# Attention over 4,096 rows on one core: the last eviction and store of projected queries, and the first weight casts, are placed ahead of the second unit's exchange issues

**Profiler page.** One profiled execution on the slowest core, in us unless ns is written; L12 is line 12 of the kernel. 1 busy time (PEld: TensorE's weight loads), 2 busy tenths in 40 slices (PEclk: granted clock), 3 DMA queues, 4 the chain that ended last, 5 costly groups with the idle time before them and its releaser, 6 DMA issues.

```text
span 726.0 us, 14700 instructions
## 1 busy us (share of the span) xinstructions
PE 693.0 (95%) x4799; PEld 473.2 (65%) x4799; DVE 602.9 (83%) x1282; ACT 437.0 (60%) x732; POOL 432.1 (60%) x436
## 2 busy tenths in 40 slices
PE   5688997899999999999999999999999999999988
PEld 4455554566766766666666666666676676766766
DVE  4889776789797879888888979797898888897896
ACT  4799562665756565665656565656566565656530
POOL 1879602565556647483756565573847575655667
PEclk9899999999999999999999999999999999999999
DMA  8298587798988988897989898787869798878473
GB/s 283 108 288 228 146 209 219 212 250 232 254 234 212 228 246 233 225 257 199 267 223 254 227 253 216 222 230 230 242 193 291 202 253 232 251 216 228 122 179 81
DMA packets 93244, 161.06 MB, mean 222 GB/s; under 512 B 20976, under 2 KB 41840, under 8 KB 93168
## 3 DMA queue, kind: packets, MB, share of 16 engines
q1 hardware_dynamic: 68432, 126.41, 62.7%
q10 hardware_dynamic: 24736, 33.72, 18.1%
HBM read 80.35 MB, written 8.39 MB: 122 GB/s over the span
## 4 chain that ended last, share of the span: by engine, by line
PE 67%; SPq 8%; DVE 8%; DMA 7%; issue 4%; POOL 3%; ACT 2%; ACTq 1%; DVEq 0%; POOLq 0%
PE bank L1443 37%; PE bank L1504 30%; SPq L420 5%; DMA g_pair<-g_scratch 2%; DMA out_y<-xy 2%; DVE rows L1128 2%; DMA rows<-in_x 1%; SPq L409 1%; DVE rows L1101 1%; DMA v_sb<-xT 1%; ACTq L789 1%; DVE top L1137 1%; SPq L372 1%; SPq L391 1%; POOL wT L625 1%
## 5 line engine op out<-in xcount | busy, mean ns | idle before, releaser
L625 POOL TENSOR_TENSOR wT<-xT,wT 128x512 f16<-128x512 f32 x233 | 268.4, 1163 | 213.5 <-ACT wT L807 210.4
L1443 PE MATMUL bank<-v_sb,wT 128*128 128x256 f16 x2796 | 343.6, 273 | 5.8 <-ACT wT L807 3.7
L1504 PE MATMUL bank<-top,a_op 128*128 128x512 f16 x1344 | 330.8, 379 | 5.0 <-DVE chunk_max L1101 2.3
L1443 PEld LDWEIGHTS bank<-v_sb,wT 128*128 128x128 f16 x2796 | 272.6, 98 | 88.7 <-ACT wT L807 4.7
L807 ACT CAST wT<-xT 128x512 f16<-128x512 f32 x233 | 139.7, 611 | 131.4 <-PE bank L1443 77.0
L1504 PEld LDWEIGHTS bank<-top,a_op 128*128 128x128 f16 x1344 | 130.4, 98 | 115.7 <-DVE chunk_max L1101 3.6
L778 ACT ACTIVATE rows<-rows,exp_bias,exp_scale 128x1024 f32<-128x1024 f32 x128 | 158.7, 1240 | 62.2 <-issue 28.4
L1101 DVE CUSTOM_DVE_ANT_0 rows<-bank,rows 128x512 f32<-128x512 f32 x256 | 173.3, 679 | 11.1 <-PE bank L1504 2.7
L1128 DVE STREAM_TRANSPOSE rows<-rows 128x1024 f32<-128x1024 f32 x128 | 158.2, 1238 | 9.1 <-ACT rows L778 9.1
L1086 DVE SCALAR_TENSOR_TENSOR rows<-rows,adj_scale,bank 128x512 f32<-128x512 f32 x64 | 47.6, 744 | 41.4 <-PE bank L1504 41.3
L1079 DVE SCALAR_TENSOR_TENSOR rows<-rows,adj_scale,bank 128x512 f32<-128x512 f32 x64 | 47.4, 741 | 23.6 <-PE bank L1504 20.6
(11 more groups left out here) (115 smaller groups left out, 478.1 us busy)
## 6 DMA issues: line engine op xcount, KB each, us to landing
rows<-in_adj SPq DMA_DIRECT2D x128, 512.0 KB, 5.8
xT<-rows SPq DMA_DIRECT2D x488, 64.0 KB, 2.9
xT<-rows ACTq DMA_DIRECT2D x488, 64.0 KB, 3.5
rows<-in_x SPq DMA_DIRECT2D x8, 512.0 KB, 5.6
xy<-in_x SPq DMA_DIRECT2D x32, 128.0 KB, 6.5
g_scratch<-xT SPq DMA_DIRECT2D x16, 256.0 KB, 3.6
g_pair<-g_scratch SPq DMA_DIRECT2D x15, 256.0 KB, 4.4
out_y<-xy SPq DMA_DIRECT2D x30, 128.0 KB, 5.5
```

The lines of the kernel that those rows point to most:

```text
L625: nc.gpsimd.tensor_tensor(split_piece(m, 1), exchanged(m), split_piece(m, 0), ALU.subtract).then_inc(split_lo, 1)
L1443: return nc.tensor.matmul(out_ap, stationary, moving, start=first, stop=last)
L1504: last = nc.tensor.matmul(ps[:], s, mv, start=first and k == 0, stop=k == 2, skip_group_check=True)
```

**Old kernel.**

| | us |
|---|---|
| median of 3 runs (lowest, highest) | 727.15 (724.83, 727.99) |
| span of the profiled execution | 726.0 |
| TensorE busy in the span | 693.0 |
| VectorE busy in the span | 602.9 |
| ScalarE busy in the span | 437.0 |
| GpSimd busy in the span | 432.1 |

**Reference program.**

```python
h = jnp.maximum(_layernorm(x, axis=-1), 0.0)
q = h @ Wq.T + bq
k = h @ Wk.T + bk
v = h @ Wv.T + bv
scale = 1.0 / jnp.sqrt(jnp.asarray(q.shape[-1], q.dtype))
a = q @ k.T * scale + adj + adj
attn = jax.nn.softmax(a, axis=-1)
return x + attn @ v          # x: 4096 x 256, adj: 4096 x 4096, float32
```

**Patch.** In SyncE's order, the store of query group 7 moves from behind to ahead of its exchange issues of unit 1. In ScalarE's order, the first two of its exchange issues of unit 1 move behind the second eviction of group 7, the casts of pieces 0 and 1 and the adjacency scaling of period 6. The casts of pieces 0 to 4 waited for all low keys, all key sums, all query projections and all value projections; now piece 0 waits for the low keys and the key sums, and piece 4 for the projections.

```diff
@@ SyncE
             move_v(7)
             store_g(6)
             refill(0, 1)
+            store_g(7)
             exchange_a(1)
-            store_g(7)
             refill(1, 0)
             exchange_a(2)
             refill(1, 1)
@@ ScalarE, high(m)
-                if m < PIECES:
-
+                if m == 0:
                     all_low_keys(act)
                     act.wait_ge(t_made, 4 * QUADS)
+                if m == PIECES - 1:
                     act.wait_ge(g_projected, DC * GROUPS)
                     act.wait_ge(v_projected, V_UNITS)
@@ ScalarE
             exponential(2, 1)
             evict_g(7, 0)
             scale_adj(5)
-            exchange_b(1, 0, 0)
             evict_g(7, 1)
             high(0)
             scale_adj(6)
             high(1)
+            exchange_b(1, 0, 0)
             exchange_b(1, 0, 2)
             exchange_b(1, 1, 0)
             exchange_b(1, 1, 2)
```

**Effect.** Run time went down by 0.78%.

| | before | after |
|---|---|---|
| median, 4 runs each (lowest, highest), us | 726.62 (724.83, 727.99) | 721.20 (720.62, 721.87) |
| ratio, 95% interval | | 0.9922 (0.9900 to 0.9943) |
| span of the profiled execution, us | 726.0 | 718.9 |

The whole change and the kernel before were timed again in a later series: 723.10 us (12 runs) against 726.60 us (21 runs), ratio 0.9967 (0.9948 to 0.9985). The kernel is faster in both comparisons, by 5.4 and by 3.5 us between the medians, and the two intervals do not meet. The ratios are worked out from the single runs, so they are not exactly those of the medians: 0.9967 stands for 2.4 us. One of the 25 runs of the kernel before that stand beside the first experiments was a slow one (1042.89 us, granted clock 0.653) and is left out of the ratios.

What follows compares the result with a forecast made beforehand. The prediction took TensorE, busy 127.51 of 128.00 us from 172 to 300 us, to pace the kernel. From 727.15 us, less 4.0 us for the earlier cast, plus 0.3 us for store traffic: 723.4 us, range 721.0 to 726.8.

Steps and rivals of the forecast that it cites:

- The held cast: Third weight piece: ScalarE's cast waits for the late query store and third exchange; TensorE's 3.49 us gap closes.
- The gain is kept to the end: TensorE, busy 127.51 of 128.00 us from 172 to 300 us, paces the rest; time won earlier reaches the end.
- The eviction ahead of the issues: ScalarE's last query eviction moves from 112.97 to near 108 us, letting SyncE store near 110 us.
- The sum of 4.0 less 0.3 us: Whole kernel: 4.0 us won by the earlier third cast, less 0.3 us for the store's traffic, from 727.15 us.
- The 4.0 us: Third cast on ScalarE directly follows the exponential, about 4.0 us earlier; the later exponential moves by the same amount.
- the term of 3.7 us: Net gain ahead of TensorE's full stretch: 4.0 us from the earlier cast less 0.3 us of store traffic.
- the 0.3 us for the store's traffic: The store's transfer, now ahead of the exchanges, costs some tenths, entered as 0.3 us.
- The way to a slower end: Store's 3.07 us transfer in a full queue stalls ScalarE's exchange issues, delaying the cast: 730.5 us; slower given 0.06.

Runs made afterwards that it cites:

- the first experiments: Against the kernel before: only SyncE's store moved ahead, ratio 0.9961; only ScalarE's new order, 0.9996; whole change with casts 0 and 1 and scaling put back, 0.9957.
- ScalarE's part alone: Kernel after with SyncE's store of query group 7 put back behind its exchange issues of unit 1; 726.30 us against 726.37 us before, ratio 0.9996.

**Why the prediction was right in its mechanism and off in its size.**

The main cause of the gain is the place of one store on SyncE's queue. With only this store moved ahead of SyncE's exchange issues of the second unit the kernel took 723.07 us, with the whole change 723.10 us, and 726.60 us before, on one chip; with ScalarE's new order alone it took 726.30 us against 726.37 us.

**The held cast (held).** The prediction said that the third unit's exchange waits until the last store of projected queries has landed, and that ScalarE's cast and TensorE's weighing wait behind it. The store moved from 118.68 to 109.99 us, ScalarE's idle time ahead of the cast went from 4.05 to 0.21 us, and TensorE's gap of 3.49 us went to none. With the store left late, and all the rest changed, the gap was there again, at 3.73 us.

**The gain is kept to the end (held).** TensorE was busy 127.51 of 128.00 us from 172 to 300 us before and after alike. After the first comparison, four series of runs with the store early had medians 2.6 to 3.5 us below that of the kernel before beside them, which is near the 3.4 us that the changed stretch itself was shorter on average (below).

**The eviction ahead of the issues (not needed).** The prediction let the early eviction on ScalarE and the early store on SyncE open the gap together, and did not ask which of them counts. With the store moved alone, ScalarE's eviction stayed late (111.74 us), SyncE waited for it and issued the store at 112.45 us, and still nothing waited for the store when the exponential at 117.73 us opened the way to the next exchange. The eight exchange issues on ScalarE's queue were the later of the two. Nor did the early casts count: with them back behind the first issues, the first cast was 1.64 us ahead of its weighing, and the kernel took 723.74 us. The lighter wait of the first cast was idle as well: in the profile after, the cast at 109.65 us was released by the first unit's exchange, and not by the query projections, whose last eviction had begun at 107.12 us.

**The sum of 4.0 less 0.3 us (mis-sized: here the prediction failed).** The 4.0 us were ScalarE's idle time ahead of the cast, and the prediction held ScalarE's exchange issues ahead of it to end near 118.65 us, as in the kernel before. They ended at 117.15 us, so the cast came 5.33 us earlier (118.75 against 124.08 us). Of the 1.50 us between the two ends, 1.31 us stood in the start of the issues (110.39 against 111.70 us) and 0.19 us in their length (6.76 against 6.95 us). In the kernel before they started behind the landing of the last values at 111.61 us, in the kernel after behind that of the first unit's exchange at 109.58 us and the first cast; both transfers were issued ahead of every changed instruction, so this part of the shift is not shown to be the change's. On TensorE the sum left out what stood behind the gap: with the 3.49 us three smaller waits for casts and low parts went, 0.60 us together. From the first weighing to the end of the gaps TensorE took 23.49 us before and 18.95 us after, so the term of 3.7 us measured 4.54 us. No run shows the 0.3 us for the store's traffic: SyncE's eight exchange issues took 6.70 us with the store ahead of them and 6.95 us without.

Over eight profiles, three with the late store took 23.49, 21.97 and 23.56 us for that stretch, and five with the early store 18.95, 19.52, 19.55, 20.29 and 19.86 us; the means differ by 23.01 - 19.63 = 3.4 us. The size of the gain thus differs between executions: ScalarE's eight issues took from 5.98 to 7.21 us in these profiles, and in a second profile of the kernel before, where they ended at 116.86 us and the store was issued at 116.59 us, the gap was 1.96 us and not 3.49 us. That 3.4 us lie near the 3.7 us of the forecast is in part luck, since the forecast came from a single profile and left the smaller waits out.

**The time and its range (too narrow).** Forecast were 723.4 us and at the least 721.0 us. The first comparison lies at that edge: the median was 721.20 us, and 0.9922 of the 726.62 us before is 720.95 us. The repeat, at 723.10 us, lies next to the forecast, though by its ratio the gain was 2.4 us. The first two spans differ by 7.1 us: 0.98 us ahead of the first weighing, 4.54 us in the stretch of the change, and 1.58 us behind it. The 0.98 us stood ahead of every changed instruction. Behind the stretch the order of the work is the same, and there the whole change took 585.3 us in one profile and 589.4 us in a second, the kernel before 586.9 and 586.0 us; of the 4.1 us between the two profiles of the whole change, 2.9 us are waits of TensorE for VectorE and GpSimd. That such shifts favoured the first four timed runs is only argued. Why the two comparisons give ratios whose intervals do not meet stays open; the store's move alone gave 0.9961 and 0.9965 on two chips.

**The way to a slower end (did not happen).** The store's transfer was to sit ahead of the exchanges and delay ScalarE's issues past the old cast; its 730.5 us were named without a sum. With the store early, the cast came at 118.75 to 120.69 us in all five profiles; with the store late it came at 122.84 us or later.

**What to carry to other kernels.**

Where a buffer must be stored before it can be refilled, look at what stands ahead of the store on its queue; it is worth asking of each queue which instruction stands behind a wait that it does not need. Before the same is done on a second engine, ask which of the two waits ends last: here the store could be issued at 112.45 us and not at 109.99 us at no cost that the times show, since eight issues on another queue ended later still. And a gain of half a per cent that a single profile gives should be forecast with the spread between executions in it: the very gap that was to be closed was 3.49 us in one profile and 1.96 us in another.

**What the runs showed of the hardware that was not expected.**

The issue of 16 exchange DMAs on two queues took times that vary: the last four on ScalarE's queue took 2.78 us in one profile of the kernel before and 3.73 us in the other, though the instructions were the same.

The clock that TensorE was granted after the gap also varied (in the windows below it is the third number from the end, 1.00 for full speed). In the first profile of the kernel before the granted clock stayed at 1.00 (2.4 GHz) through a gap of 3.49 us:

```profile
123.00:124.00 1.00, 0.00 (x0) 0.00 (x0) 0.00 (x0) 0.00 (x0) 0.00 (x0) 1.00 0.63 205
124.00:126.00 2.00, 1.06 (x9) 0.72 (x10) 0.00 (x0) 1.07 (x2) 1.16 (x1) 1.00 0.79 190
```

With ScalarE's part alone, a gap of 3.73 us, the windows read:

```profile
124.00:125.00 1.00, 0.00 (x0) 0.00 (x0) 0.00 (x0) 0.00 (x0) 0.00 (x0) 0.75 0.68 264
...
128.00:130.00 2.00, 2.00 (x8) 0.99 (x7) 0.00 (x0) 1.42 (x2) 0.35 (x1) 0.50 0.84 200
130.00:131.00 1.00, 1.00 (x7) 0.69 (x6) 0.52 (x1) 1.00 (x4) 0.00 (x0) 0.50 0.89 164
131.00:132.00 1.00, 1.00 (x8) 0.76 (x7) 1.00 (x2) 0.47 (x1) 0.97 (x1) 0.83 0.80 295
```

There the clock fell to 0.50 (1.2 GHz) inside the gap and stayed there until 131 us and some tenths. In the second profile of the kernel before the gap was only 1.96 us and ended at 123.52 us; the granted clock was 0.87 in the window from 123 to 124 us and 0.50 in the next three. The Trainium skill, on its page "TensorE: Matmul & The Clock Gate", section "Part 1: The HAM clock gate (the "warmup" mystery)", says that the array runs at 1.2 GHz when it has been idle and that activity releases it to 2.4 GHz; two of these three gaps agree (0.50 of the granted clock after them), the third, at 1.00 throughout, does not show it. In both profiles of the whole change no such fall stands in this stretch. Part of what a closed gap gives back can so be clock, but here no cost of the fall shows in the stretch from the first weighing to the end of the gaps. With the gap of 1.96 us and the half clock it took 21.97 us, 1.52 us less than the 23.49 us with the gap of 3.49 us and the full clock, which is the difference of the gaps. With the gap of 3.73 us and the half clock it took 23.56 us, and the two waits for VectorE behind the gap (1.02 and 0.47 us at the full clock) were gone; that the slower products took their place is argued from this and was not tested.
